# Attention scores in four 32-row strips of the array, and the probabilities turned on VectorE instead of TensorE

## The edit

A turn now takes 32 queries against all 4096 keys: eight score matmuls with 32 columns of weights each, which write partitions 0 to 31, 32 to 63, 64 to 95 and 96 to 127 of PSUM, each strip against other keys. A query's row then lies in four partitions, and four turns make a group whose four maxima and sums are joined over partitions by two small f32 matmuls a group (`gather`, `denominators`), with six small VectorE instructions around them. The eight transposes of TensorE in a turn and the moves of their result out of PSUM are gone. VectorE rescales each piece (without the lower bound TINY) and then transposes it from SBUF to SBUF in 32x32 blocks of 4-byte words, each a pair of bf16 probabilities; the values' matmuls read one half of each pair with a stride. The transposes of V pick every fourth column to match the order of the keys.

```diff
+    row_stats = e(nc.sbuf_tensor("row_stats", [128, 64], F32))
+    negm, lsum, below, fch = [row_stats[:, 16 * i:16 * i + 16] for i in range(4)]
+    spread = e(nc.sbuf_tensor("spread", [128, 32], F32))
+    least = e(nc.sbuf_tensor("least", [128, 4], F32))
+    part = e(nc.sbuf_tensor("part", [128, 8], F32))
+    rden = e(nc.sbuf_tensor("rden", [128, 4], F32))
+    gch = e(nc.sbuf_tensor("gch", [128, 16], F32))
+    quad = e(nc.sbuf_tensor("quad", [128, 144], F32))
+    same_row, own_group = quad[:, 0:128], quad[:, 128:144]
...
+    FLAG = 11
+    PLAG = 10
+    VLAG = FLAG + 16
...
             def scores(s):
-                h, r, c = s // 64, (s % 64) // 4, s % 4
+                h, r = s // 64, s % 64
                 if s % 64 == 0:
                     eng.wait_ge(sPE, job_no[("K", h, 7)] + 1)
                 if s >= 2:
                     eng.wait_ge(sE, s - 1)
+                keys = KB[h % 2].rearrange("p (t u) -> p t u", t=8)
                 for j in range(2):
-                    mm = eng.matmul(psS[:, (s % 2) * 1024 + j * 512:(s % 2) * 1024 + (j + 1) * 512],
-                                    QB[h % 2][:, r * 128:(r + 1) * 128],
-                                    KB[h % 2][:, c * 1024 + j * 512:c * 1024 + (j + 1) * 512],
-                                    start=True, stop=True)
+                    for a in range(4):
+                        mm = eng.matmul(psS[32 * a:32 * a + 32, (s % 2) * 1024 + j * 512:(s % 2) * 1024 + (j + 1) * 512],
+                                        QB[h % 2][:, r * 32:(r + 1) * 32],
+                                        keys[:, 4 * j:4 * j + 4, 128 * a:128 * a + 128],
+                                        start=True, stop=True)
                 mm.then_inc(sS, 1)
 
-            def turned(i):
-                R, c = i // 4, i % 4
-                eng.wait_ge(sRS, i + 1)
-                if i >= 1:
-                    acts, dves = evac_count(i - 1)
-                    eng.wait_ge(sTA, acts)
-                    eng.wait_ge(sTD, dves)
-                for w in range(8):
-                    mm = eng.transpose(psQ[:, w * 128:(w + 1) * 128],
-                                       PB[R % 4][:, c * 1024 + w * 128:c * 1024 + (w + 1) * 128], identb[:, :])
-                mm.then_inc(sTP, 1)
+            def gather(R):
+                if R == 0:
+                    eng.wait_ge(sLd, 48)
+                else:
+                    eng.wait_ge(sG, R)
+                eng.wait_ge(sSP, R + 1)
+                eng.matmul(psX[:, (R % 2) * 16:(R % 2) * 16 + 16], same_row,
+                           spread[:, (R % 2) * 16:(R % 2) * 16 + 16], start=True, stop=True).then_inc(sGA, 1)
+
+            def denominators(R):
+                eng.wait_ge(sPA, R + 1)
+                eng.matmul(psX[:, 32 + (R % 2) * 4:36 + (R % 2) * 4], same_row,
+                           part[:, (R % 2) * 4:(R % 2) * 4 + 4], start=True, stop=True).then_inc(sDN, 1)
 
             def values(G, first, last):
                 if first == 0:
-                    acts, dves = evac_count(16 * G + 15)
-                    eng.wait_ge(sTA, acts)
-                    eng.wait_ge(sTD, dves)
+                    eng.wait_ge(sTD, 16 * G + 16)
...
+                                    PT[G % 2].rearrange("p (b q e) -> p b q e", b=16, e=2)[:, (kt // 4) * 2 + kt % 4 // 2, :, kt % 2],
...
-                if 0 <= s - 1 - TLAG < NSTEP:
-                    turned(s - 1 - TLAG)
+                if s % 4 == 2 and 0 <= s // 4 - 1 < NRB:
+                    gather(s // 4 - 1)
...
+                if s % 4 == 0 and 0 <= s // 4 - 2 < NRB:
+                    denominators(s // 4 - 2)
...
-            def place(i):
-                G, j, c = i // 16, (i // 4) % 4, i % 4
-                eng.wait_ge(sTP, i + 1)
-                if G >= 2:
-                    eng.wait_ge(sAV, G - 1)
-                eng.copy(PT[G % 2].bitcast(F32).rearrange("p (k q) -> p k q", k=32)[:, 8 * c:8 * c + 8, j * 64:(j + 1) * 64],
-                         psQ[:, :].bitcast(F32).rearrange("p (k q) -> p k q", k=8)).then_inc(sTA, 1)
-
             def exponent(s):
                 R, c = s // 4, s % 4
-                b = (R % 3) * 4
+                b = (R % 4) * 4
                 eng.wait_ge(sM, s + 1)
                 if c == 0 and R >= 4:
-                    eng.wait_ge(sTP, 4 * (R - 3))
+                    eng.wait_ge(sTD, 4 * (R - 3))
                 eng.activation(PB[R % 4][:, c * 1024:(c + 1) * 1024], psS[:, (s % 2) * 1024:(s % 2 + 1) * 1024],
                                AF.Exp, bias=negm[:, b + c:b + c + 1],
                                accum_out=lsum[:, b + c:b + c + 1]).then_inc(sE, 1)
 
             def factors(R):
-                b = (R % 3) * 4
-                eng.wait_ge(sN, R + 1)
-                eng.activation(fch[:, b:b + 4], negm[:, b:b + 4], AF.Exp, scale=np.float32(-1.0),
-                               bias=negM[:, R % 3:R % 3 + 1]).then_inc(sF, 1)
+                b = (R % 4) * 4
+                eng.wait_ge(sBE, R + 1)
+                eng.activation(fch[:, b:b + 4], below[:, b:b + 4], AF.Exp).then_inc(sF, 1)
 
...
-                i = s - 1 - TLAG
-                if 0 <= i < NSTEP and not on_dve(i):
-                    place(i)
...
-                    if s % 4 == 3:
-                        factors(s // 4)
+                if s % 4 == 2 and 0 <= s // 4 - 1 < NRB:
+                    factors(s // 4 - 1)
...
             def maximum(s):
-                R, c = s // 4, s % 4
-                b = (R % 3) * 4
+                b = (s // 4 % 4) * 4 + s % 4
                 eng.wait_ge(sS, s + 1)
-                eng.reduce_max(negm[:, b + c:b + c + 1], psS[:, (s % 2) * 1024:(s % 2 + 1) * 1024],
+                eng.reduce_max(negm[:, b:b + 1], psS[:, (s % 2) * 1024:(s % 2 + 1) * 1024],
                                axis=AX.X, negate=True).then_inc(sM, 1)
-                if c == 3:
-                    eng.wait_ge(sM, s + 1)
-                    eng.tensor_reduce(negM[:, R % 3:R % 3 + 1], negm[:, b:b + 4], axis=AX.X,
-                                      op=ALU.min).then_inc(sN, 1)
-
-            def gains(R):
-                b = (R % 3) * 4
+
+            def spread_out(R):
+                b = (R % 4) * 4
+                eng.wait_ge(sM, 4 * R + 4)
+                if R == 0:
+                    eng.wait_ge(sLd, 48)
+                if R >= 2:
+                    eng.wait_ge(sGA, R - 1)
+                eng.tensor_tensor(spread[:, (R % 2) * 16:(R % 2) * 16 + 16].rearrange("p (a c) -> p a c", a=4),
+                                  negm[:, b:b + 4].unsqueeze(1).broadcast_to([128, 4, 4]),
+                                  own_group.rearrange("p (a c) -> p a c", a=4), ALU.mult).then_inc(sSP, 1)
+
+            def differences(R):
+                b = (R % 4) * 4
+                eng.wait_ge(sGA, R + 1)
+                eng.tensor_reduce(least[:, :], psX[:, (R % 2) * 16:(R % 2) * 16 + 16].rearrange("p (a c) -> p c a", a=4),
+                                  axis=AX.X, op=ALU.min).then_inc(sLE, 1)
+                eng.wait_ge(sLE, R + 1)
+                eng.tensor_sub(below[:, b:b + 4], least[:, :], negm[:, b:b + 4]).then_inc(sBE, 1)
+
+            def products(R):
+                b = (R % 4) * 4
                 eng.wait_ge(sF, R + 1)
                 eng.wait_ge(sE, 4 * R + 4)
-                eng.scalar_tensor_tensor(den[:, 0:4], fch[:, b:b + 4], 1.0, lsum[:, b:b + 4], ALU.mult, ALU.mult,
-                                         accum_out=den[:, 4:5]).then_inc(sDV, 1)
-                eng.wait_ge(sDV, 2 * R + 1)
-                eng.reciprocal(den[:, 5:6], den[:, 4:5]).then_inc(sDV, 1)
-                eng.wait_ge(sDV, 2 * R + 2)
-                eng.tensor_scalar(gch[:, b:b + 4], fch[:, b:b + 4], den[:, 5:6], None, ALU.mult).then_inc(sG, 1)
-
-            def rescale(R, c):
-                b = (R % 3) * 4
+                if R >= 2:
+                    eng.wait_ge(sDN, R - 1)
+                eng.tensor_mul(part[:, (R % 2) * 4:(R % 2) * 4 + 4], fch[:, b:b + 4], lsum[:, b:b + 4]).then_inc(sPA, 1)
+
+            def gains(R):
+                b = (R % 4) * 4
+                eng.wait_ge(sDN, R + 1)
+                eng.reciprocal(rden[:, :], psX[:, 32 + (R % 2) * 4:36 + (R % 2) * 4]).then_inc(sRD, 1)
+                eng.wait_ge(sRD, R + 1)
+                eng.tensor_mul(gch[:, b:b + 4], fch[:, b:b + 4], rden[:, :]).then_inc(sG, 1)
+
+            def rescale(i):
+                R, c = i // 4, i % 4
+                b = (R % 4) * 4
                 if c == 0:
                     eng.wait_ge(sG, R + 1)
                 p = PB[R % 4][:, c * 1024:(c + 1) * 1024]
-                eng.tensor_scalar(p, p, gch[:, b + c:b + c + 1], TINY, ALU.mult, ALU.max).then_inc(sRS, 1)
-
-            def place(i):
-                G, j, c = i // 16, (i // 4) % 4, i % 4
-                eng.wait_ge(sTP, i + 1)
+                eng.tensor_scalar(p, p, gch[:, b + c:b + c + 1], None, ALU.mult).then_inc(sRS, 1)
+
```

(100 more changed lines are left out.)

## What the kernel has to compute

```python
xq = (x @ wq.T).reshape(bsz, seqlen, H, HD)
xk = (x @ wk.T).reshape(bsz, seqlen, H, HD)
xv = (x @ wv.T).reshape(bsz, seqlen, H, HD)
scores = jnp.einsum('bqhd,bkhd->bhqk', xq, xk)
probs = jax.nn.softmax(scores.astype(jnp.float32), axis=-1).astype(xq.dtype)
out = jnp.einsum('bhqk,bkhd->bqhd', probs, xv).reshape(bsz, seqlen, dim)
return out @ wo.T
...
x = _layernorm(x + _L0_attn_ref(x, L0_attn_wq, L0_attn_wk, L0_attn_wv, L0_attn_wo), axis=-1)
x = _layernorm(x + _L0_ffn_ref(x, L0_ffn_A, L0_ffn_B, L0_ffn_Wr, L0_ffn_br), axis=-1)
```

## Where the time went without the edit

| | before |
|---|---|
| time, median of 3 runs | 3040.84 us (3038.82 to 3186.95) |
| profiled execution, span of the slowest core | 3040.1 us |
| TensorE busy | 2888.1 us (95%) |
| VectorE busy | 2146.7 us (71%) |
| ScalarE busy | 2114.6 us (70%) |
| chain that ended last: PE | 86% |
| mean granted TensorE clock, slowest core | 0.988 |

### One profiled run, no edit

One profiled execution on the slowest core, in us unless ns is written; L12 is line 12 of the kernel. 1 busy time (PEld: TensorE's weight loads), 2 busy tenths in 40 slices (PEclk: granted clock), 3 DMA queues, 4 the chain that ended last, 5 costly groups with the idle time before them and its releaser, 6 DMA issues.

```text
span 3040.1 us, 61280 instructions; the slowest of 8 cores (3024.7 to 3040.1 us)
## 1 busy us (share of the span) xinstructions
PE 2888.1 (95%) x20032; PEld 1546.2 (51%) x20032; DVE 2146.7 (71%) x4144; ACT 2114.6 (70%) x3874; POOL 91.0 (3%) x172
## 2 busy tenths in 40 slices
PE   5599999999999999999999999999999998999996
PEld 2245555555555555555555555555555553444442
DVE  0077777777777777777777877777777779635554
ACT  1177777777777777777777777777777778746665
POOL 0000000000000000000000000000000000000000
PEclk9899999999999999999999999999999999999998
DMA  9976666675757575757474747475656547172221
GB/s 143 150 128 118 119 122 119 117 133 115 136 106 131 107 131 115 136 101 149 92 145 101 139 99 145 93 144 107 133 118 122 104 92 129 46 163 78 69 70 70
DMA packets 44558, 352.14 MB, mean 116 GB/s; under 512 B 4448, under 2 KB 20832, under 8 KB 23008
## 3 DMA queue, kind: packets, MB, share of 16 engines
q0 software_dynamic: 24192, 314.62, 56.2%
q1 hardware_dynamic: 20064, 33.60, 3.2%
HBM read 637.64 MB, written 25.17 MB: 218 GB/s over the span
## 4 chain that ended last, share of the span: by engine, by line
PE 86%; DMA 7%; issue 3%; DVE 2%; ACT 2%; ACTq 0%; DVEq 0%; POOL 0%; POOLq 0%
PE psP L328 33%; PE psQ L354 14%; PE psS L340 13%; PE psO L368 13%; PE psD L386 7%; DMA big<-xch 6%; PE psE L460 2%; PE psH L446 2%; PE psP L323 1%; DVE negm L626 1%; DMA big<-wh 1%; ACT big L499 0%; ACT big L515 0%; DVE big L649 0%; PE psT L419 0%
## 5 line engine op out<-in xcount | busy, mean ns | idle before, releaser
L626 DVE TENSOR_REDUCE negm<-psS 128x1 f32<-128x1024 f32 x1024 | 1250.6, 1221 | 303.9 <-PE psS L340 301.6
L328 PE MATMUL psP<-big 128*128 128x512 bf16 x5120 | 1286.9, 382 | 78.1 <-DMA big<-xch 76.5
L515 ACT ACTIVATE big<-psS,negm 128x1024 bf16<-128x1024 f32 x768 | 859.6, 1119 | 382.5 <-DVE negm L626 380.9
L328 PEld LDWEIGHTS psP<-big 128*128 128x128 bf16 x5120 | 461.5, 98 | 460.2 <-issue 102.1
L340 PE MATMUL psS<-big 128*128 128x512 bf16 x2048 | 609.4, 379 | 15.1 <-ACT big L515 11.5
L368 PE MATMUL psO<-big 128*128 128x512 bf16 x2048 | 598.6, 379 | 0.0
L506 ACT COPY big<-psQ 128x512 f32<-128x512 f32 x784 | 456.4, 582 | 108.4 <-PE psQ L354 105.5
L354 PEld LDWEIGHTS psQ<-identb,big 128*128 128x128 bf16 x6144 | 396.7, 98 | 218.2 <-issue 74.3
L354 PE MATMUL psQ<-identb,big 128*128 128x128 bf16 x6144 | 467.9, 219 | 9.0 <-issue 2.6
L515 ACT ACTIVATE pb<-psS,negm 128x1024 bf16<-128x1024 f32 x256 | 286.6, 1120 | 148.1 <-DVE negm L626 147.7
L649 DVE TENSOR_SCALAR big<-big,gch 128x1024 bf16<-128x1024 bf16 x768 | 336.3, 480 | 0.0
(11 more groups left out here) (80 smaller groups left out, 1293.3 us busy)
## 6 DMA issues: line engine op xcount, KB each, us to landing
big<-xch POOLq DMA_DIRECT2D x128, 2048.0 KB, 14.7
big<-wh POOLq DMA_DIRECT2D x15, 1536.0 KB, 23.4
adram<-ost SPq DMA_DIRECT2D x64, 128.0 KB, 6.9
big<-woch POOLq DMA_DIRECT2D x4, 2048.0 KB, 40.3
big<-adram SPq DMA_DIRECT2D x4, 2048.0 KB, 13.4
y<-big SPq DMA_DIRECT2D x8, 1024.0 KB, 4.3
y<-pb SPq DMA_DIRECT2D x8, 1024.0 KB, 4.1
big<-xres POOLq DMA_DIRECT2D x13, 512.0 KB, 7.5
```

The source lines that it names most:

```text
L328: mm = eng.matmul(bank, WB[hp % 2][:, m * 2048 + k * 128:m * 2048 + (k + 1) * 128], XB[t % 2][:, k * 512:(k + 1) * 512], start=(k == 0), s ...
L515: eng.activation(PB[R % 4][:, c * 1024:(c + 1) * 1024], psS[:, (s % 2) * 1024:(s % 2 + 1) * 1024], AF.Exp, bias=negm[:, b + c:b + c + 1], ...
L626: eng.reduce_max(negm[:, b + c:b + c + 1], psS[:, (s % 2) * 1024:(s % 2 + 1) * 1024], axis=AX.X, negate=True).then_inc(sM, 1)
```

## Timing with the edit

Slower: a run takes 1.2% more time than it did.

| | before | after |
|---|---|---|
| time, median | 3039.93 us (4 runs) | 3077.95 us (4 runs) |
| ratio to before, 95% interval | | 1.0122 (1.0106 to 1.0138) |
| span of the profiled slowest core | 3040.1 us | 3075.3 us |
| first and last maximum of the turns start at | 141.5 and 2636.9 us | 142.2 and 2676.0 us |

The kernel became 1.2% slower, where 3345 us had been forecast. The last maximum starts 39.1 us later and the span grew by 35.2 us: the whole change lies in the turns, and the stages before and behind them stayed as they were, within 4 us.

What follows compares the result with a forecast made beforehand. VectorE was to bound the turns at 1.22 + 0.48 + 0.69 + 0.34 = 2.73 us; 0.30 us over the earlier 2.43 us, by 1024 turns, adds about 307 us, giving 3345 us, 8 times in 10 between 3230 and 3450 us.

Steps and rivals of the forecast that it cites:

- VectorE becomes the limit: In the turns, VectorE's 2.73 us would exceed TensorE's 2.0 us, so VectorE would set the pace, with few waits.
- the direction: Whole kernel: slower by over 2% was given 0.88, within 2% 0.08, faster by over 2% 0.04.
- the sum for VectorE's turn: VectorE's work in each turn after the change: maximum, rescale, transpose and small instructions added up to 2.73 us.
- 1.22 (maximum): VectorE in each turn: one maximum is kept, at 1.22 us.
- 0.48 (rescale): VectorE in each turn: one rescale is kept, at 0.48 us.
- 0.69 (transpose): VectorE in each turn: one added transpose of 128x512 words, priced as the 128x512 f32 copy, 0.69 us.
- 0.34 (joining): VectorE: a group's six small instructions at about 0.17 us, with three dependent gaps of about 0.11 us, 0.34 us per turn.
- one of 0.30 us: Each turn: VectorE's 2.73 us against the earlier turn of 2.43 us, 0.30 us more, about 307 us by 1024 turns.
- The way named to a time that is not slower: VectorE's transpose moves two words a cycle and takes about 0.43 us; turn 2.47 us, kernel about 3080 us.
- TensorE's own turn of about 2.0 us: TensorE in each turn: losing eight transposes, 0.45 us of the chain, leaves about 2.0 us.
- the four strips run side by side: TensorE's scores: eight strip matmuls cost the earlier two's 0.43 us; one after another, TensorE's turn is 3.26 us, kernel about 3890 us.

## Afterwards

### Why the prediction missed its size

- **That VectorE becomes the limit held, and so did the direction.** With one TensorE matmul less in every turn the kernel took 3072.58 us against 3077.95; with half of each transpose left out on VectorE it took 2930.33 us. VectorE is busy 2306 of 2420 us in the turns and waits for no other engine.
- **The main cause of the loss**: VectorE's turn is 2.467 us, and TensorE's turn before was 2.430 us. The three long instructions (maximum, rescale, transpose) follow each other at 1.11, 0.39 and 0.63 us, 2.13 us in all; joining the four partial maxima and sums over partitions adds about 0.34 us, of which 110.2 us / 981 = 0.112 us is idle. 0.037 us by 1024 turns is the 38 us measured. Putting independent work between the dependent small instructions, with nothing else changed, gave 2953.69 us, a ratio of 0.9694 to the kernel before the change: the idle joins decide on which side the change ends.
- **The step that failed was the sum for VectorE's turn, 1.22 (maximum) + 0.48 (rescale) + 0.69 (transpose) + 0.34 (joining) = 2.73 us.** It added the lengths of records, but records of independent VectorE instructions overlap, the three long ones by 0.07 to 0.09 us each. As lengths the terms were right: after the change the records' lengths and the idle time between them also come to (2568 + 114) / 981 = 2.73 us a turn. The turn took 2.467 us, because 0.267 us of those are covered by two records at once. Counting them twice turned an excess of 0.037 us over TensorE's turn into one of 0.30 us. The profile before already showed the overlap: the rescale's group there was busy 327.6 us in 748 instructions, 438 ns each, while their mean length was 480 ns, and two in a row stood as 0.87 us, not 0.96. The copy of 0.69 us, the row that priced the transpose, was followed by the next maximum after 0.61 us. With 0.08 us taken from each of the three long terms the sum would have been 2.49 us a turn, and the time, as an estimate, about 3100 us. VectorE's timeline before:

```profile
1501.77 0.87 DVE L649 TENSOR_SCALAR big<-big,gch 128x1024 bf16<-128x1024 bf16 x2
1503.53 0.69 DVE L656 COPY big<-psQ 128x512 f32<-128x512 f32 x1 [0.89 <-PE psQ L354]
1504.14 1.21 DVE L626 TENSOR_REDUCE negm<-psS 128x1 f32<-128x1024 f32 x1
```

- **Each term by itself was right within 0.03 us.** The transpose's record takes 0.704 us (0.69 by a copy of the same size), the maximum's 1.195 us (for 1.22). The six small instructions of four turns, with their gaps, were put at 0.34 us a turn. The four turns from the maximum at 1499.98 us to that at 1509.84 us show the same: (9.86 - 4 x 2.13) / 4 = 0.335.
- **The way named to a time that is not slower, a transpose at twice the rate that takes 0.43 us, did not happen.** Its 3080 us lies by the measured time by chance. Half of the words (256) took 438 ns for 704 ns, so a word costs 266 / 256 = 1.04 ns, and the whole transpose kept a record of 0.704 us.
- **TensorE's own turn of about 2.0 us was too low as well; it did not show, as VectorE lay above it.** With VectorE's rescale and half of its transposes left out, TensorE was busy 99% at 2.31 us a turn. The transposes it lost were worth 0.45 us; 0.12 us went back into the scores (0.55 for 0.43 us), 0.11 us in three turns of four into a late start behind the strips (five projections 1.19 for 1.08 us), and about 0.11 us a turn into the two small f32 matmuls per four turns (0.33 and 0.12 us in the chain). With full score matmuls in place of the strips TensorE was busy 2.05 us a turn for 2.28, but the kernel's earliest core ended only 137 us sooner, partly for waits on input data.
- **That the four strips run side by side held.** Eight of them take 0.55 us, where eight in a row at 0.216 us would take 1.73 us. The Trainium skill, "TensorE: Matmul & The Clock Gate", section "Measured speedup vs the span model", has 2.38 times for three column strips of 512 columns; the chain here has 1.73 / 0.55, about 3.1 times for four. On the late start: behind strips the first projection and the load of its weights begin together (1504.49 and 1504.48 us in the kernel without the rescale and half of each transpose), while behind full score matmuls the load begins 0.22 us ahead (1501.00 for 1501.22 us). The Trainium skill, "TensorEngine Tiling (Array Packing)", section "Key Properties", says that a change of the tiling mode drains TensorE; the trace agrees as far as it goes, with those 0.11 us behind the strips, but no run shows that a drain is what costs them.

### What to carry to other kernels

Price an engine that is about to become the limit by start-to-start spacing, not by the mean length of its records. The starts in a timeline give it; a group's busy time over its count gives it only where instructions of that group follow each other, as the two rescales before did. Put work that is already ready between small instructions that read each other's results; here that alone was worth 4% of the kernel. A share in the chain of waits names a path, and an experiment that takes work from that engine shows whether it has slack.

### What the hardware showed that was not expected

Records of independent VectorE instructions mostly overlap, the long ones by 0.07 to 0.09 us, while an instruction that reads the result of the one just before it starts about 0.1 to 0.17 us after that one's end: the reciprocal of 0.15 us and the product that reads it lie 0.25 us apart, and with the maximum between them the reciprocal's slot shrinks to 0.06 us, as the timeline of the kernel with the small instructions in the new order shows.

```profile
1508.58 0.14 DVE L661 RECIPROCAL rden<-psX 128x4 f32<-128x4 f32 x1
1508.64 1.18 DVE L625 TENSOR_REDUCE row_stats<-psS 128x1 f32<-128x1024 f32 x1
1509.76 0.14 DVE L666 TENSOR_TENSOR gch<-row_stats,rden 128x4 f32<-128x4 f32 x1
```

The Trainium skill, "Vector Engine (DVE) Microarchitecture Reference", section "5.2 Measured stream behaviour on trn2", has 1.0417 ns a column (one element in each partition) and about 75 ns for an instruction once the queue overlaps them. An estimate from these two figures of the Trainium skill is 1.14 us for the maximum and 0.61 us for the transpose; the trace agrees within 0.03 us, with 1.11 and 0.63 us from start to start.

Strip matmuls make what follows them late, by 0.11 us of projections or 0.2 us of a small f32 matmul (0.33 us behind the strips, 0.13 us behind full matmuls). A busy share of 99% counts this time as work.
